# Preparing the patch planes of a two-block vision kernel: centred plane pairs in PSUM, rounded and subtracted from there

## The chip, the cores and the metric

The kernel runs on one Trainium2 chip with all 8 NeuronCores, one image per core and nothing exchanged between cores. The metric is the device time of the slowest core in microseconds (us); the number given for a kernel is the median of its runs.

## The reference, cut to what matters

```
x: (8, 256, 128, 128) float32                      # one image per core
# layer 0, on group-normalised x (32 groups of 8 channels)
z    = einsum('bchpwq,ocpq->bohw', gn(x) in 4x4 patches, w_embed) + b_embed   # 32x32 tokens, 256 channels
qkv  = z @ w_qkv.T + b_qkv                         # 8 heads of 32
attn = softmax(q*scale @ k.T + relative position bias)
out  = attn @ v @ w_proj.T + b_proj
x    = x + (each token expanded to a 4x4 patch by w_unembed) + b_unembed
# layer 1, a frequency gate on gn(x)
spectral = einsum('bchw,fhw->bcf', gn(x), four DCT planes)       # (u,v) in {0,1}x{0,1}
gate     = sigmoid(mean over f of w2 @ relu(w1 @ spectral))
x        = x + gn(x) * gate
```

Matrix products that need more than one rounded operand are made as three: high x high, high x low, low x high, where "high" is a value rounded to TensorE's fp32r form and "low" is the rest, value minus high.

## The kernel before

Channels are cut into two halves of 128, which lie on the partitions; a whole image (2 x 16384 values for each partition) lies in `image`. One program is written for each engine, and the engines meet at semaphores; every engine works strictly in the order of its program.

**The opening.** The image is loaded in sixteen pieces. VectorE takes statistics of 512 values at a time (`x_stats`, 32 for each channel half) and makes the group mean of the first half; the bias table is made beside it.

**The embed stage.** 32 steps e. A step takes one channel half `ch`, one row p of the 4x4 patch, two neighbouring columns q and q+1 of the patch, and half of the tokens (`nh`): 2 x 512 values for each partition, of which each column's lie 4 values (16 bytes) apart in `image`. Steps 0 to 15 are of the first channel half, 16 to 31 of the second. A step has three parts:
- ScalarE (L584) writes the centred values, rounded, as the high part of a slot of `x_split`. There are three slots, so it waits until TensorE has used the slot three steps before (`embed_mm`).
- VectorE (L794), in two instructions of 512 values, makes the low part: image minus mean minus high.
- TensorE (L1056) multiplies: 2 columns x 2 output halves x 3 products, 12 matmuls of 128x512, into PSUM tiles 0 and 1.

Between the steps lie the weights: ScalarE's `embed_weight_high` (L571), and the low parts, ten on VectorE (`weight_low`, L741) and six on GpSimd (L442, L444), at steps set by `weights_after`. VectorE also does the second channel half's statistics in steps 0 to 12 (`STATS_AFTER`), its aggregate, mean and variance after steps 12 to 14.

**The row sums for the gate.** The four DCT sums of x itself are made from chunks of 8 image rows. There are 16 chunks n for each channel half. A chunk is four GpSimd instructions of 1024 values (L485, L489, L491, L508, `take_rows`). The first six are read from `image`, as the attention overwrites it later; chunks 6 to 15 are loaded again by GpSimd's own queue (L280), those from 16 on by SyncE's queue, each after GpSimd is done with chunk n-2. VectorE does the last three chunks of the second half itself (`ROWS_ON_VECTOR`), in ten instructions between the steps 16 to 30 and four folds after step 31 (`row_operation`, `row_fold`), with sums in the two idle PSUM tiles; so GpSimd has 29 chunks.

**After it.** q, k and v are made, and the attention runs over 64 tiles (scores, bias and minimum on VectorE L890, exponential on ScalarE L650, transposes on TensorE L1128, high and low parts L635 and L912, value products L1145). SyncE's queue has this order: loads of the last row chunks, then a wait for the last score (`score_mm`), four loads of x back into `image` (`load_x_again`, L392), a wait for `spec_x` (the row sums of x, folded on VectorE in `spec_of_x`), and the loads of `basis`, `mlp1`, `mlp2` (L398 to L400). The expansion (L1214, L955) needs the image again, and its third group waits for products with `basis` (`z2_sums`). Then come the gate and the stores.

```
            sp.wait_ge(s["score_mm"], TILES)
            for i in range(PT):
                load_x_again(i)
            sp.wait_ge(s["spec_x"], 9)
            sp.dma_start(basis[:, :, :], a["basis"]).then_inc(s["gate_in"], 16)
```

Of the kernel before, what the change touches and what calls it, by code (L numbers as in the profile page):

```python
# [22 lines left out]
C, H, W = 256, 128, 128  # L23
# [36 lines left out]
STATS_AFTER = [2] * 6 + [3] * 6 + [2]  # L60
STATS_DONE_AT = len(STATS_AFTER) - 1

# [16 lines left out]
def build(nc, a, plane_sums):  # L79
# [11 lines left out]
    with ctx:  # L91
# [52 lines left out]
        def sb(name, shape, dt=f32):  # L144
# [3 lines left out]
        r = region([("late_3", [128, 2, 512], f32r)], [("row_part", [128, ROWS, W], f32)],  # L148
                   [("ident_r", [128, 128], f32r)])
        late_parts, row_part, ident_r = [r["late_3"]], r["row_part"], r["ident_r"]  # L150
# [37 lines left out]
        spec_part = vec[:, 64:68]  # L188
# [6 lines left out]
        row_sums = [ps[:, :].rearrange("c (r w) -> c r w", w=W) for ps in (PS[2], banks)]  # L195
# [6 lines left out]
        for name in (  # L202
# [8 lines left out]
            "bq_done relu_done tab_done xh_done wh_done wq_done z_done high_done vh_done late_high exp_done "  # L211
# [6 lines left out]
            "row_step row_fold spec_link spec_done zf_done gate_link gate_done fin_dve "  # L218
# [82 lines left out]
        def _(sp):  # L301
# [95 lines left out]
            sp.wait_ge(s["spec_x"], 9)  # L397
# [135 lines left out]
        def _(act):  # L533
# [164 lines left out]
        def _(dve):  # L698
# [31 lines left out]
            def x_dev(ch):  # L730
                dve.wait_ge(s["gm_mm"], ch + 1)
                group_dev(slice(ch, ch + 1), score_ps[:, ch:ch + 1], "dev_done", 5 * ch)

            def x_veps(ch):
                dve.wait_ge(s["gv_mm"], ch + 1)
                nc.vector.tensor_scalar(veps[:, ch:ch + 1], score_ps[:, 2 + ch:3 + ch], GN_EPS, None, ALU.add)\
# [22 lines left out]
            def row_products(i, u):  # L759

# [578 lines left out]
```

## Time and profile before

| | |
|---|---|
| median of 3 runs | 662.36 us (659.63 to 666.36) |
| span of the profiled execution, slowest core (core 3) | 669.6 us |
| spans of the eight cores in it | 653.0 to 669.6 us |
| busy: PE, DVE, ACT, POOL | 73%, 84%, 43%, 52% |
| instructions | 6374 |

PE is TensorE's matmuls, PEld its weight loads, DVE VectorE, ACT ScalarE, POOL GpSimd, SP SyncE; SPq is SyncE's queue. The profile shows the slowest core of one execution. That execution has its span alone as a time of its own: 669.6 us, 7.2 above the median of the timed runs.

### The profile page before, as it was taken

The numbers are of one execution on the slowest core, as the hardware profiler recorded it, in microseconds if no ns is written. First come the engines' busy times: TensorE is split into PE (matmuls) and PEld (weight loads), VectorE is DVE, ScalarE is ACT, GpSimd is POOL, SyncE is SP. The second block draws the span as 40 slices with busy tenths as digits, with TensorE's granted clock in tenths as the row PEclk, the third lists the DMA queues.
The fourth block names the chain that finished last, engine by engine and source line by source line (L and its number), as shares of the span: only waits on it lengthen the run. The fifth ranks groups of instructions, "written<-read, shape, count | busy, mean of one in ns | idle before, by whom it ended". The sixth has DMA issues, their size and how long they took to land.

```text
span 669.6 us, 6374 instructions; the slowest of 8 cores (653.0 to 669.6 us)
## 1 busy us (share of the span) xinstructions
PE 489.9 (73%) x2268; PEld 374.6 (56%) x2268; DVE 559.6 (84%) x578; ACT 290.7 (43%) x346; POOL 347.9 (52%) x189
## 2 busy tenths in 40 slices
PE   8789786647366689999995999989298878882000
PEld 3136565435254456899994998886286556662000
DVE  5989999999999956898899899997259999997600
ACT  5586446232232115788883888863000010000900
POOL 7923776999999998002889988911001121100000
PEclk9898777666667698888886889999779999996555
DMA  8998733031312159367335254149975610100899
GB/s 223 328 341 241 142 60 63 2 76 34 89 36 56 39 139 230 87 147 189 91 76 121 64 122 92 32 112 242 234 194 149 175 34 31 32 16 0 320 353 330
DMA packets 68191, 89.44 MB, mean 134 GB/s; under 512 B 20088, under 2 KB 53176, under 8 KB 64056
## 3 DMA queue, kind: packets, MB, share of 16 engines
q1 hardware_dynamic: 65760, 78.88, 42.4%
q10 hardware_dynamic: 960, 4.92, 3.2%
q0 software_dynamic: 1440, 5.24, 3.0%
q8 instruction: 18, 0.29, 0.2%
q14 instruction: 13, 0.11, 0.1%
HBM read 65.83 MB, written 18.97 MB: 127 GB/s over the span
## 4 chain that ended last, share of the span: by engine, by line
DVE 44%; PE 25%; issue 7%; SPq 6%; DMA 6%; ACT 5%; ACTq 1%; POOL 0%; POOLq 0%; DVEq 0%
DVE x_split L794 19%; PE wide L1128 7%; PE banks L1145 7%; DVE bn L942 6%; DVE image L955 6%; PE wide L1116 5%; SPq L392 4%; DMA image<-in_x 4%; DVE bn L716 3%; DVE w_low L741 3%; ACT image L693 2%; DVE row_part L763 2%; ACT pt_high L635 2%; DVE pt_low L912 2%; SPq L398 1%
## 5 line engine op out<-in xcount | busy, mean ns | idle before, releaser
L1056 PE MATMUL wide<-x_split,w_high 128*128 128x512 f32 x256 | 106.8, 507 | 66.8 <-DVE x_split L794 64.9
L794 DVE SCALAR_TENSOR_TENSOR x_split<-image,vec,x_split 128x512 fp32r<-128x512 f32 x64 | 135.4, 2157 | 0.9 <-ACT x_split L584 0.9
L584 ACT ACTIVATE x_split<-image,vec 128x1024 fp32r<-128x1024 f32 x32 | 69.9, 2187 | 100.2 <-PE wide L1056 97.9
L1056 PEld LDWEIGHTS wide<-x_split,w_high 128*128 128x128 f32 x256 | 61.1, 251 | 92.8 <-DVE x_split L794 80.8
L1214 PE MATMUL wide<-z,w_high 128*128 128x512 f32 x256 | 83.6, 408 | 17.5 <-DVE image L955 17.3
L525 POOL TENSOR_TENSOR w_low<-w_raw,w_high 128x512 fp32r<-128x512 f32 x14 | 18.0, 1292 | 136.2 <-ACT w_high L655 136.2
L912 DVE TENSOR_TENSOR pt_low<-wide,pt_high 128x1024 fp32r<-128x1024 f32 x64 | 78.1, 1222 | 12.4 <-ACT pt_high L635 12.4
L890 DVE CUSTOM_DVE_ANT_0 logit<-wide,bias 128x1024 f32<-128x1024 f32 x64 | 77.8, 1216 | 7.4 <-PE wide L1116 7.4
L650 ACT ACTIVATE prob<-logit,neg_max 128x1024 f32<-128x1024 f32 x64 | 73.4, 1148 | 13.7 <-DVE neg_max L890 13.7
L1128 PE MATMUL wide<-consts,prob 128*128 128x128 f32 x512 | 76.7, 300 | 2.7 <-DVE pt_low L912 2.4
L635 ACT ACTIVATE pt_high<-wide 128x1024 fp32r<-128x1024 f32 x64 | 65.3, 1020 | 25.1 <-PE banks L1145 24.9
L508 POOL TENSOR_TENSOR dct_sums<-dct_sums,x_rows 128x1024 f32<-128x1024 f32 x27 | 72.1, 2669 | 0.2
L1145 PE MATMUL banks<-pt_high,v 128*128 128x256 f32 x256 | 69.8, 302 | 1.2 <-DVE attended L902 1.2
L1145 PE MATMUL banks<-pt_low,v 128*128 128x256 f32 x256 | 69.3, 300 | 0.0
L1128 PEld LDWEIGHTS wide<-consts,prob 128*128 128x128 f32 x512 | 64.0, 152 | 8.1 <-ACT prob L650 4.7
L955 DVE SCALAR_TENSOR_TENSOR image<-wide,vec,image 128x1024 f32<-128x1024 f32 (+1 forms) x34 | 65.9, 1948 | 2.6 <-PE wide L1214 2.6
L489 POOL TENSOR_TENSOR dct_sums<-dct_sums,x_rows 128x1024 f32<-128x1024 f32 x27 | 66.7, 2471 | 0.4
L1214 PEld LDWEIGHTS wide<-z,w_high 128*128 128x128 f32 x256 | 46.3, 190 | 36.4 <-DVE image L955 26.8
L942 DVE BATCH_NORM_STATS2 bn<-image 128x6 f32<-128x512 f32 x64 | 66.1, 1087 | 0.0
L1056 PE MATMUL wide<-x_split,w_low 128*128 128x512 f32 x128 | 61.9, 483 | 0.0
L491 POOL TENSOR_TENSOR x_rows<-x_rows,consts 128x1024 f32<-128x1024 f32 x27 | 58.3, 2160 | 2.1
L1116 PE MATMUL wide<-k_stack,q_stack 96*128 96x512 f32 x128 | 51.4, 486 | 8.8 <-DVE neg_max L890 8.8
(156 smaller groups left out, 791.5 us busy)
## 6 DMA issues: line engine op xcount, KB each, us to landing
image<-in_x SPq DMA_DIRECT2D x16, 1024.0 KB, 21.2
image<-in_x SPq DMA_DIRECT2D x8, 2048.0 KB, 17.3
x_out<-image SPq DMA_DIRECT2D x16, 1024.0 KB, 18.2
x_rows<-in_x SPq DMA_DIRECT2D x13, 512.0 KB, 5.1
x_rows<-in_x POOLq DMA_DIRECT2D x10, 512.0 KB, 5.0
bias<-bias_windows ACTq DMA_DIRECT2D x20, 240.0 KB, 7.0
w_raw<-in_w_embed SPq DMA_DIRECT2D x16, 256.0 KB, 4.3
w_raw<-in_w_unembed SPq DMA_DIRECT2D x16, 256.0 KB, 3.0
```

The costliest lines, as they stand in the source:

```text
L635: nc.scalar.activation(pt_at(pt_high, t - 2), turn_ps[t % 2][:, :].rearrange("m (k n) -> m k n", k=8), ACT.Identity).then_inc(s["pth_done" ...
L650: nc.scalar.activation(prob[:, t % 2, :], logit[:, t % 2, :], ACT.Exp, bias=mn[:, t:t + 1], scale=-1.0, accum_out=total[:, t:t + 1]).then_ ...
L794: ins = nc.vector.scalar_tensor_tensor(x_split(e)[:, 1, j, :].rearrange("c (h w) -> c h w", w=WP_), planes[:, ch, p, q + j, 16 * nh:16 * n ...
L890: nc.vector.tensor_tensor_reduce(out=logit[:, t % 2, :], in0=score_ps[:, :], in1=bias[:, h % 2, off:off + N], scale=1.0, scalar=3.0e38, op ...
L912: nc.vector.tensor_tensor(pt_at(pt_low, t - 2), turn_ps[t % 2][:, :].rearrange("m (k n) -> m k n", k=8), pt_at(pt_high, t - 2).bitcast(f32 ...
L942: ins = nc.vector.bn_stats(bn[:, 8 * p + 2 * q + i, :], planes[:, oh, p, q, 16 * i:16 * i + 16, :])
L955: nc.vector.scalar_tensor_tensor(at, un_ps[g % 2][:, 512 * first:512 * last + 512].rearrange("c (h w) -> c h w", w=WP_), b_un[:, oh:oh + 1 ...
L1056: ins = nc.tensor.matmul(PS[oh][:, 512 * nh:512 * nh + 512], parts[wt][:, q, 128 * oh:128 * oh + 128], x_split(e)[:, xt, q, :], start=e in ...
L1116: ins = nc.tensor.matmul(score_ps[:, 512 * mh:512 * mh + 512], q_stack[0:96, h, 128 * nt:128 * nt + 128], k_stack[0:96, h, 512 * mh:512 * ...
L1128: ins = nc.tensor.transpose(turn_ps[t % 2][:, 128 * mt:128 * mt + 128], prob[:, t % 2, 128 * mt:128 * mt + 128], ident)
L1145: ins = nc.tensor.matmul(o_ps[u % 2][:, :], v[:, mt, VW * h:VW * h + 128], part[:, u % 2, mt, :], start=mt == 0 and part is pt_high, stop= ...
L1214: ins = nc.tensor.matmul(un_ps[g % 2][:, 512 * nh:512 * nh + 512], parts[wt][:, ch, g % 2, :], z2[:, zt, ch, 512 * nh:512 * nh + 512], sta ...
```

## The change

The two idle PSUM tiles (wide2 and banks) become two buffers `centred_ps`. For each step ScalarE writes the centred values, unrounded, into one of them in a single instruction; both its access patterns run over h, w and, innermost, the two neighbouring columns, so that the reads go in pairs of adjacent values and the writes go in turn to the two halves (two PSUM banks) of the tile. The high part is a contiguous copy of that tile to `x_split`, made by ScalarE in the steps 1, 3, 5, 7, 9, 11, 13 and by VectorE in the other 25. The low part is one VectorE subtraction of 1024 values, tile minus high. ScalarE's gather of step e waits for the low part of step e-2.

As the tiles are taken, VectorE's row work goes: GpSimd gets all 32 chunks. The group sums of the second channel half use column 0 of the two tiles between two of their uses, after waits; the sum for `b_proj` moves from step 11 to the end of the stage. The statistics finish at step 11, the mean is made after step 14, the variance after step 15, and two weights move from the steps 15 and 16 to 16 and 17.

```diff
-STATS_AFTER = [2] * 6 + [3] * 6 + [2]
+STATS_AFTER = [2] * 4 + [3] * 8
+HIGH_ON_ACT = (1, 3, 5, 7, 9, 11, 13)
-ROWS_ON_VECTOR = 3
-ROW_OPS_AFTER = (16, 17, 20, 21, 22, 24, 25, 28, 29, 30)
-LOADS = 2 * ROW_LOADS - ROWS_ON_VECTOR
+LOADS = 2 * ROW_LOADS
...
-        row_sums = [ps[:, :].rearrange("c (r w) -> c r w", w=W) for ps in (PS[2], banks)]
+        centred_ps = [ps[:, :].rearrange("c (q n) -> c q n", q=2) for ps in (PS[2], banks)]
...
+        def group_ps(ch, what):
+            if ch == 0:
+                return PS[0][:, what:what + 1]
+            return centred_ps[(STATS_DONE_AT + what) % 2][:, 0, 0:1]
...
-            moved = {0: 0, 1: 1, 4: 7, 8: 15, 9: 16}
+            moved = {0: 0, 1: 1, 4: 7, 8: 16, 9: 17}
...
-            sp.wait_ge(s["spec_x"], 9)
+            sp.wait_ge(s["spec_x"], 8)
...
 # ScalarE, step e
-                if e == 2:
+                act.wait_ge(s["dev_done"], 5 * (ch + 1))
+                if e == 1:
                     table_rows(TAB_STEPS - 2)
-                if e == 3:
                     table_rows(TAB_STEPS - 1)
-                act.wait_ge(s["dev_done"], 5 * (ch + 1))
-                if e >= 3:
-                    act.wait_ge(s["embed_mm"], e - 2)
-                nc.scalar.activation(x_split(e)[:, 0, :, :].rearrange("c q (h w) -> c q h w", w=WP_),
-                                     planes[:, ch, p, q:q + 2, 16 * nh:16 * nh + 16, :], ACT.Identity,
-                                     bias=negm[:, ch:ch + 1]).then_inc(s["xh_done"], 1)
+                    act.wait_ge(s["tab_done"], TAB_STEPS)
+                if e >= 2:
+                    act.wait_ge(s["xl_done"], e - 1)
+                if e == STATS_DONE_AT + 4:
+                    act.wait_ge(s["dev_done"], 10)
+                if e == STATS_DONE_AT + 5:
+                    act.wait_ge(s["veps_done"], 2)
+                nc.scalar.activation(centred_ps[e % 2].rearrange("c q (h w) -> c h w q", w=WP_),
+                                     planes[:, ch, p, q:q + 2, 16 * nh:16 * nh + 16, :].rearrange("c q h w -> c h w q"),
+                                     ACT.Identity, bias=negm[:, ch:ch + 1]).then_inc(s["c_done"], 1)
+                if e in HIGH_ON_ACT:
+                    act.wait_ge(s["c_done"], e + 1)
+                    if e >= 3:
+                        act.wait_ge(s["embed_mm"], e - 2)
+                    nc.scalar.activation(x_split(e)[:, 0, :, :], centred_ps[e % 2], ACT.Identity)\
+                        .then_inc(s["xh_act"], 1)
...
 # VectorE, step e (row_products, row_add, row_operation, row_fold are gone)
-                dve.wait_ge(s["xh_done"], e + 1)
-                for j in range(2):
-                    ins = nc.vector.scalar_tensor_tensor(
-                        x_split(e)[:, 1, j, :].rearrange("c (h w) -> c h w", w=WP_),
-                        planes[:, ch, p, q + j, 16 * nh:16 * nh + 16, :], mean[:, ch:ch + 1],
-                        x_split(e)[:, 0, j, :].bitcast(f32).rearrange("c (h w) -> c h w", w=WP_), ALU.subtract, ALU.subtract)
-                ins.then_inc(s["xl_done"], 1)
+                dve.wait_ge(s["c_done"], e + 1)
+                if e in HIGH_ON_ACT:
+                    dve.wait_ge(s["xh_act"], HIGH_ON_ACT.index(e) + 1)
+                else:
+                    if e >= 3:
+                        dve.wait_ge(s["embed_mm"], e - 2)
+                    on_vector += 1
+                    nc.vector.tensor_copy(x_split(e)[:, 0, :, :], centred_ps[e % 2]).then_inc(s["xh_dve"], 1)
+                    if e < len(STATS_AFTER):
+                        x_stats(1, done)
+                    dve.wait_ge(s["xh_dve"], on_vector)
+                nc.vector.tensor_tensor(x_split(e)[:, 1, :, :], centred_ps[e % 2], x_split(e)[:, 0, :, :].bitcast(f32),
+                                        ALU.subtract).then_inc(s["xl_done"], 1)
...
-                if e == STATS_DONE_AT + 1:
+                if e == STATS_DONE_AT + 3:
                     x_dev(1)
-                if e == STATS_DONE_AT + 2:
+                if e == STATS_DONE_AT + 4:
                     x_veps(1)
-                if e in ROW_OPS_AFTER:
-                    row_operation(ROW_OPS_AFTER.index(e))
...
-            row_fold(0)
             dve.wait_ge(s["embed_mm"], SUBS)
             nc.vector.tensor_scalar(z[:, 1, :], PS[1][:, :], b_embed[:, 1:2], None, ALU.add).then_inc(s["z_dve"], 1)
-            row_fold(1)
...
 # TensorE, after the matmuls of step e
                 if e == STATS_DONE_AT:
+                    pe.wait_ge(s["xl_done"], STATS_DONE_AT + 3)
                     x_group_mean(1)
                 if e == STATS_DONE_AT + 1:
+                    pe.wait_ge(s["xl_done"], STATS_DONE_AT + 4)
                     x_group_var(1)
-                if e == 11:
+                if e == SUBS - 2:
+                    pe.wait_ge(s["xl_done"], SUBS - 1)
...
-            pe.wait_ge(s["row_fold"], 2)
+            pe.wait_ge(s["bp_done"], 1)
```

## Rows read from the trace of the kernel before

**Rows 1.** The chain of work that ended last, by line, share of the span.

```profile
DVE x_split L794 19%; PE wide L1128 7%; PE banks L1145 7%; DVE bn L942 6%; DVE image L955 6%; PE wide L1116 5%; SPq L392 4%; DMA image<-in_x 4%; DVE bn L716 3%; DVE w_low L741 3%; ACT image L693 2%; DVE row_part L763 2%; ACT pt_high L635 2%
```

**Rows 2.** Costliest groups: shapes, count, busy us, mean ns, idle before, releaser.

```profile
L794 DVE SCALAR_TENSOR_TENSOR x_split<-image,vec,x_split 128x512 fp32r<-128x512 f32 x64 | 135.4, 2157 | 0.9 <-ACT x_split L584 0.9
L584 ACT ACTIVATE x_split<-image,vec 128x1024 fp32r<-128x1024 f32 x32 | 69.9, 2187 | 100.2 <-PE wide L1056 97.9
L912 DVE TENSOR_TENSOR pt_low<-wide,pt_high 128x1024 fp32r<-128x1024 f32 x64 | 78.1, 1222 | 12.4 <-ACT pt_high L635 12.4
L635 ACT ACTIVATE pt_high<-wide 128x1024 fp32r<-128x1024 f32 x64 | 65.3, 1020 | 25.1 <-PE banks L1145 24.9
```

**Rows 3.** Line 794: shortest, median, longest ns, first and last start.

```profile
L794 DVE SCALAR_TENSOR_TENSOR x_split<-image,vec,x_split x64: 1130/2264/3533, 39.7 to 232.2; 128x512 fp32r<-128x512 f32 x64
```

**Rows 4.** Groups of VectorE and of GpSimd between 110 and 240 us.

```profile
L794 DVE SCALAR_TENSOR_TENSOR x_split<-image,vec,x_split 128x512 fp32r<-128x512 f32 x32 | 88.8, 2815 | 0.0
L741 DVE SCALAR_TENSOR_TENSOR w_low<-w_raw,vec,w_high 128x512 fp32r<-128x512 f32 x8 | 19.1, 2383 | 0.1
...
L829 DVE TENSOR_SCALAR z<-wide,vec 128x1024 f32<-128x1024 f32 x1 | 1.3, 1284 | 0.7 <-PE wide L1056 0.7
...
L508 POOL TENSOR_TENSOR dct_sums<-dct_sums,x_rows 128x1024 f32<-128x1024 f32 x12 | 36.3, 3029 | 0.0
L489 POOL TENSOR_TENSOR dct_sums<-dct_sums,x_rows 128x1024 f32<-128x1024 f32 x12 | 30.4, 2531 | 0.2
L491 POOL TENSOR_TENSOR x_rows<-x_rows,consts 128x1024 f32<-128x1024 f32 x11 | 27.3, 2486 | 0.9
L485 POOL TENSOR_TENSOR x_rows<-x_rows,consts 128x1024 f32<-128x1024 f32 x8 | 20.5, 2562 | 0.3 <-DMA x_rows<-in_x 0.3
```

**Rows 5.** Groups of GpSimd between 310 and 440 us.

```profile
L489 POOL TENSOR_TENSOR dct_sums<-dct_sums,x_rows 128x1024 f32<-128x1024 f32 x12 | 28.7, 2388 | 0.1
L508 POOL TENSOR_TENSOR dct_sums<-dct_sums,x_rows 128x1024 f32<-128x1024 f32 x12 | 28.6, 2387 | 0.1
L485 POOL TENSOR_TENSOR x_rows<-x_rows,consts 128x1024 f32<-128x1024 f32 x12 | 22.8, 1898 | 12.6 <-DMA x_rows<-in_x 12.3
L491 POOL TENSOR_TENSOR x_rows<-x_rows,consts 128x1024 f32<-128x1024 f32 x12 | 22.8, 1898 | 0.9
```

**Rows 6.** Other groups: VectorE's statistics; ScalarE's final pass and embed weights.

```profile
L716 DVE BATCH_NORM_STATS2 bn<-image 128x6 f32<-128x512 f32 x64 | 39.9, 683 | 5.1 <-DMA image<-in_x 5.1
...
L693 ACT ACTIVATE image<-image,vec 128x2048 f32<-128x2048 f32 x8 | 16.0, 2081 | 1.0 <-DVE vec L1001 1.0
...
L571 ACT ACTIVATE w_high<-w_raw,vec 128x512 fp32r<-128x512 f32 x16 | 11.5, 728 | 3.9 <-POOL vec L449 3.9
```

**Rows 7.** Stretches: length, PE, PEld, DVE, ACT, POOL busy (count), PE clock, DMA.

```profile
58.50:68.50 10.00, 9.98 (x36) 7.49 (x36) 10.00 (x12) 8.00 (x5) 3.42 (x3) 0.81 0.64 190
150.00:155.00 5.00, 5.00 (x12) 3.73 (x12) 5.00 (x2) 0.00 (x0) 4.72 (x3) 0.50 0.08 29
```

**Rows 8.** GpSimd in order of time: start, us, line, operation, idle before.

```profile
107.16 2.45 POOL L485 TENSOR_TENSOR x_rows<-image,consts 128x1024 f32<-128x1024 f32 x1
...
243.05 1.90 POOL L485 TENSOR_TENSOR x_rows<-x_rows,consts 128x1024 f32<-128x1024 f32 x1 [0.76 <-DMA x_rows<-in_x]
...
268.74 0.73 POOL L502 TENSOR_TENSOR dct_rows<-dct_sums 128x256 f32<-128x256 f32 x1
313.72 1.90 POOL L480 TENSOR_TENSOR dct_sums<-x_rows,consts 128x1024 f32<-128x1024 f32 x1 [44.25 <-DMA x_rows<-in_x]
...
436.96 0.73 POOL L502 TENSOR_TENSOR dct_rows<-dct_sums 128x256 f32<-128x256 f32 x1
```

**Rows 9.** In order of time: ScalarE's z, SyncE's row loads, its loads of x.

```profile
237.96 1.11 ACT L595 ACTIVATE z<-wide,vec 128x1024 f32<-128x1024 f32 x1 [18.02 <-PE wide L1056]
...
306.19 111.86 SPq L280 DMA_DIRECT2D x_rows<-in_x  x13
...
441.18 26.33 SPq L392 DMA_DIRECT2D image<-in_x  x4
```

More of the change, by code:

```diff
@@ L731, in x_dev @@
                 dve.wait_ge(s["gm_mm"], ch + 1)
-                group_dev(slice(ch, ch + 1), score_ps[:, ch:ch + 1], "dev_done", 5 * ch)
+                group_dev(slice(ch, ch + 1), group_ps(ch, 0), "dev_done", 5 * ch)
             def x_veps(ch):
                 dve.wait_ge(s["gv_mm"], ch + 1)
-                nc.vector.tensor_scalar(veps[:, ch:ch + 1], score_ps[:, 2 + ch:3 + ch], GN_EPS, None, ALU.add)\
+                nc.vector.tensor_scalar(veps[:, ch:ch + 1], group_ps(ch, 1), GN_EPS, None, ALU.add)\
                     .then_inc(s["veps_done"], 1)
@@ L756, in _ @@
             x_veps(0)
-            def row_products(i, u):
-                k = ROW_LOADS - ROWS_ON_VECTOR + i
-                src = image_rows(1, k) if u == 0 else row_sums[0] if i == 0 else row_part[:, :, :]
-                return nc.vector.tensor_tensor(row_part[:, :, :] if i else row_sums[u], src, row_weights(k)[u], ALU.mult)
-            def row_add(u):
-                return nc.vector.tensor_tensor(row_sums[u], row_sums[u], row_part[:, :, :], ALU.add)
-            def row_operation(n):
-                if n:
-                    dve.wait_ge(s["row_step"], n)
-                else:
-                    dve.wait_ge(s["tab_done"], TAB_STEPS)
-                    dve.wait_ge(s["bp_done"], 1)
-                i, kind = (0, n) if n < 2 else ((n - 2) // 4 + 1, (n - 2) % 4)
-                ins = row_products(i, kind) if i == 0 else row_add(kind // 2) if kind % 2 else row_products(i, kind // 2)
-                ins.then_inc(s["row_step"], 1)
@@ L778, in row_fold @@
-            def row_fold(u):
-                dve.wait_ge(s["row_step"], len(ROW_OPS_AFTER))
-                for vv in range(2):
-                    if u or vv:
-                        dve.wait_ge(s["row_fold"], 2 * u + vv)
-                    nc.vector.tensor_tensor_reduce(
-                        out=row_part[:, :, :], in0=row_sums[u], in1=cos_w[:, vv, :].unsqueeze(1).broadcast_to([128, ROWS, W]),
-                        scale=1.0, scalar=0.0, op0=ALU.mult, op1=ALU.add,
-                        accum_out=spec_part[:, 2 * u + vv:2 * u + vv + 1]).then_inc(s["row_fold"], 1)
@@ L802, in _ @@
                 if e < len(STATS_AFTER):
-                    for i in range(done, done + STATS_AFTER[e]):
+                    for i in range(done + (e not in HIGH_ON_ACT), done + STATS_AFTER[e]):
                         x_stats(1, i)
@@ L807, in _ @@
                     x_aggregate(1)
-                if e == STATS_DONE_AT + 1:
+                if e == STATS_DONE_AT + 3:
                     x_dev(1)
-                if e == STATS_DONE_AT + 2:
+                if e == STATS_DONE_AT + 4:
                     x_veps(1)
-                if e in ROW_OPS_AFTER:
-                    row_operation(ROW_OPS_AFTER.index(e))
-                if e == 15:
-                    dve.wait_ge(s["bp_mm"], 1)
-                    nc.vector.tensor_tensor(b_proj, score_ps[:, 8:10], b_proj, ALU.add).then_inc(s["bp_done"], 1)
+            dve.wait_ge(s["bp_mm"], 1)
+            nc.vector.tensor_tensor(b_proj, score_ps[:, 8:10], b_proj, ALU.add).then_inc(s["bp_done"], 1)
             def head_bias(which, half):
@@ L860, in spec_of_x @@
                             .then_inc(s["spec_x"], 1)
-                if ch == 1:
-                    dve.wait_ge(s["spec_x"], 8)
-                    nc.vector.tensor_tensor(spec[:, 1, :], spec[:, 1, :], spec_part, ALU.add).then_inc(s["spec_x"], 1)
             def spread_total(half):
@@ L976, in _ @@
             dve.wait_ge(s["y_mm"], 1)
-            dve.wait_ge(s["spec_x"], 9)
+            dve.wait_ge(s["spec_x"], 8)
             y_of = PB[1][:, 0:8].rearrange("p (o f) -> p o f", f=4)
```

20 lines of the change are left out of this document (7 added, 13 removed).

## The prediction

> **What bounds the kernel now.** I read the chain that ended last first [rows 1]: the largest single share, 19%, is VectorE's line 794, the low parts of the embed stage, and the same engine adds the weights' low parts (3%) and the row products (2%). Then the groups [rows 2]: line 794 waited 0.9 us in all, so in this stage VectorE is never out of work, while ScalarE's gather (L584) sat 97.9 us idle for TensorE, which in turn is late because of VectorE. The stage runs from the first gather, some 2 us ahead of the 39.7 of [rows 3], to z at 237.96 [rows 9]: 200.5 us for 32 steps. It has two halves, split where GpSimd goes on with its third row chunk, right after the second channel half's statistics, at 107.2 [rows 8]: 69.7 us for the steps 0 to 15 and 130.8 us for 16 to 31, 8.2 us a step.
>
> Why the second half is so slow is in the durations: an instruction of line 794 takes 1.13 us at its best and 3.5 at its worst [rows 3], and its mean is 2.82 us where GpSimd is busy without a break [rows 4]. GpSimd's own four operations, too, take 2.53, 3.03, 2.56 and 2.49 us there, 10.6 together, and only 2.39, 2.39, 1.90 and 1.90, 8.6 together, in the attention [rows 4, 5]. What differs is VectorE's diet: in the attention it reads one operand from PSUM, and line 912 keeps 1.22 us for 1024 values [rows 2] beside a busy GpSimd. So two SBUF inputs on VectorE and GpSimd's work stretch each other; one input from PSUM does not.
>
> **The change, VectorE.** Removed: 2 x 2.82 = 5.6 us a step in the second half, and the ten row operations and four folds. Added: for each step one subtraction of 1024 values, tile minus high, the form of line 912, 1.22 us; and in 25 steps one copy from PSUM. No copy of this form is in the trace; its nearest rows are z's addition from PSUM, 1.28 us for 1024 [rows 4], and L912's 1.22. I take 1.28. The eight weight parts of the second half still read two SBUF operands: 8 x 2.38 = 19.0. Sum of the second half: 16 x (1.22 + 1.28) + 19.0 = 59.0, 3.7 us a step; with some 0.2 for the two dependent steps (copy, then subtraction of what was copied) 3.9, or 62 us.
> First half: 16 x 1.22 + 9 copies x 1.28 + 32 statistics x 0.68 [rows 6] + some 3 for two weight parts and the aggregate = 56 us, after the first gather: 37.5 + 2.2 + 56 = 96. The means are now made after step 14 and the variance after step 15, each with a ScalarE gather that waits for it: I add two exposed gathers and the small operations, 7 us: 103, against 107.2. Statistics finish a step sooner, and may meet loads still on the way; it is a few us at most and in the 7.
>
> **ScalarE.** The gather's price is the unknown. It reads pairs of neighbours in place of single values 16 bytes apart, and writes the pair to two banks. Below, a contiguous pass costs 2.08 us for 2048 values, 1.04 for 1024 [rows 6]; the present gather with its stepped reads 2.19 [rows 2]. Above: if the alternating write costs the same factor of 2.1 once more, 4.6 us. I take 2.2, the row it is nearest to. ScalarE then has 2.2 + 7/32 x 1.02 (high parts, as L635) + 0.5 x 0.73 (weights, [rows 6]) = 2.8 us a step, below VectorE's 3.9: it is hidden, and also costs nothing at 1.04. With the two tiles the loop of gather, copy, subtraction is (2.2 + 1.3 + 1.2 + 0.3)/2 = 2.5 us a step, hidden too. If that cover is gone, ScalarE sets the pace itself (first rival).
> The Trainium skill, page Advanced Engine Details and Errata, sections SBUF Cachelines and PSUM Cachelines, has a rule for each side: reads need at least two hits on a 16-byte line, which the pair gives, so 1.04 us; and in PSUM every two consecutive elements should be contiguous, which the alternating write breaks. By the first the sum stays as it is; by the second the first rival below comes about.
>
> **TensorE.** Its 12 matmuls take 3.3 us in a stretch without gaps at a granted clock of 0.81, mostly the upper level of 2.4 GHz, and 5.0 us at 0.50, that is 1.2 GHz [rows 7]. In the second half the clock now falls after gaps of some us in its work. At 3.9 us a step it would have short gaps only, as in the first half; I take 3.3, hidden. The moved b_proj sums stand ahead of its last step: step 31 and they come after VectorE's end, some 5 us; before, 3 us stood there.
>
> **Sum of the stage.** 103 + 5 (gather 16 and the first weight's low part, both of which wait for the new mean and scale) + 62 + 5 = 175, against 238: 63 us earlier. The folds after the stage lay beside z and TensorE's q and k products; they give nothing more.
>
> **GpSimd and SyncE's queue: what is late next.** The attention would end 63 us earlier, with SyncE's reload of x at 441.2 - 63 = 378 in place of 441.2 [rows 9]. But SyncE must first issue the last row chunk, and there are now three more. First channel half: before, 107.2 to 269.5 (268.7 + 0.7) = 162.3 us [rows 8]. Of these, twelve chunks up to 243 lose up to 10.6 - 8.6 = 2.0 us each, 24 in all; VectorE's work with two SBUF inputs falls from nearly all of its time to 19 of 72 us, so I take three quarters, 18; and the waits for loads rise from 0.3 us to the 0.8 at 243.05 [rows 8] or more, 6 us over ten loads. It starts at 103: 103 + 162.3 - 12 = 253. SyncE gets to the row loads at 306.2 - 63 = 243 [rows 9], so the first is there by then and the idle 44 us [rows 8] go. Second half: before, thirteen chunks took 313.7 to 437.7 = 124 us; three more at (8.6 + 1.0 of waits, 12.3 over twelve [rows 5]) = 9.6 make 153. End: 406. SyncE's last row load came at 306.2 + 111.9 = 418.1, 19.6 before GpSimd's end; now at 386.5. That is after 378. So the reload starts at 386.5 in place of 441.2: 54.7 us gained of the 63, and 8 stay behind GpSimd.
> Next comes the wait for the row sums of x: GpSimd's end 406, and four folds on VectorE, up to 2 us each: 412. SyncE is through with its four reloads at 386.5 + 26.3 = 413 [rows 9]; it does not bind. From there everything is as before.
>
> **Forecast.** 669.6 - 55 = 615 for the profiled execution. That one lay 7.2 us above the median; its stages are the same ones, and I carry the difference over: 662.4 - 55 = 607 us.
>
> **Rivals.**
> 1. *The alternating write is dear (4.6 us).* ScalarE's sum: 32 x 4.6 + 7 x 1.02 + 16 x 0.73 + 5 for gaps = 171; the stage ends at 37.5 + 171 + 11 (the middle and the end) = 220, 18 us gained: 644. For it: any 16-byte step costs twice here, 2.19 against 1.04. Against: those rows are all of SBUF.
> 2. *Slower than before, ScalarE's gather at over 5.1 us.* The same sum reaches the present 200.5 at (200.5 - 11 - 7.1 - 11.7 - 5)/32 = 5.2 us for a gather. At 6.6, three times the stepped read, it gives +46: 708. Nothing in the trace writes so, hence it can't be ruled out, but no row of ScalarE costs over 2.2 ns a value.
> 3. *TensorE stays at the lower level.* 16 x 5.0 = 80 in place of 62 in the second half: the stage ends at 193, 45 us gained and GpSimd not felt: 617. For it: 5.0 us at 0.50 is what the second half shows now. Against: it shows it behind gaps that go.
> 4. *GpSimd is not relieved,* as another load (the weight parts, the statistics, fewer gaps in the DMA) holds it: its first half takes 162 + 3 and the chain ends 15 us later: 40 gained, 622.
> 5. *GpSimd is faster than I count,* so the embed stage alone sets the gain of 63: 599.
> 6. *The pair read brings nothing:* this is within my forecast, since the gather at 2.2 is hidden.
>
> **Chances.** Forecast (600 to 613) 0.47; rival 3 0.15; rival 4 0.13; rival 5 0.11; rival 1 0.08; rival 2 0.04; something small of both signs (within 1%, about what a measurement of this kernel can tell from none) 0.02. The range takes in the forecast and the rivals 3, 4 and 5: 595 to 628, 0.86 less their edges. Faster by over 1%: 0.94; within 1%: 0.02; slower: 0.04.
>
> **What would show it.** In the changed kernel's groups: subtraction near 1.22 us and copy near 1.28, whatever GpSimd does; the gather between 1.0 and 2.3; GpSimd's four operations near 8.8 us in the embed stage. In order of time: z near 175, GpSimd without a pause from the first to the second channel half, its end near 406 with SyncE's reload right behind the last row load rather than behind the last score. The chain that ended last should run through GpSimd's rows in the attention. It would be wrong if the gather shows over 4 us, if TensorE's clock is near 0.5 in the second half, or if the attention itself stretches.

## The result, and the profile after

| | median | range | ratio to before, 95% interval |
|---|---|---|---|
| before, same runs | 664.36 us | 659.63 to 675.32 | |
| changed kernel | 598.07 us | 596.64 to 603.17 | 0.902 (0.894 to 0.910) |
| changed kernel, again with the second group below | 598.62 us | 596.24 to 601.99 | 0.900 (0.894 to 0.906) |

The gain is 66 us, where 55 were forecast and 607 us given. The time lies in the range of 595 to 628, below the forecast's own 600 to 613. The profiled execution spans 594.8 us on its slowest core. Some executions of every kernel run a few per cent slower, one half of the chip at a lower granted clock; medians and ranges are of all executions, ratios of the others alone.

First the costliest groups of the two engines that share the work, between 105 and 175 us (line, engine, operation, tiles, shapes, count; busy us, mean ns; idle before):

```profile
L754 DVE SCALAR_TENSOR_TENSOR w_low<-w_raw,vec,w_high 128x512 fp32r<-128x512 f32 x6 | 12.6, 2106 | 0.0
L786 DVE TENSOR_TENSOR x_split<-wide,x_split 128x1024 fp32r<-128x1024 f32 x7 | 8.6, 1225 | 0.2
...
L782 DVE CAST x_split<-banks 128x1024 fp32r<-128x1024 f32 x7 | 8.5, 1212 | 0.0
...
L492 POOL TENSOR_TENSOR dct_sums<-dct_sums,x_rows 128x1024 f32<-128x1024 f32 x8 | 19.5, 2439 | 0.1
L511 POOL TENSOR_TENSOR dct_sums<-dct_sums,x_rows 128x1024 f32<-128x1024 f32 x8 | 19.0, 2379 | 0.0
L494 POOL TENSOR_TENSOR x_rows<-x_rows,consts 128x1024 f32<-128x1024 f32 x7 | 13.6, 1948 | 0.5
L488 POOL TENSOR_TENSOR x_rows<-x_rows,consts 128x1024 f32<-128x1024 f32 x5 | 9.5, 1898 | 0.0
```

Against [rows 4]: a step's low part was 2 x 2.82 us and is 1.22, the copy is 1.21, and GpSimd's four operations are 8.7 us in place of 10.6. Then the gather (shortest, median, longest ns; first and last start):

```profile
L591 ACT ACTIVATE wide<-image,vec x16: 1169/1238/1298, 36.9 to 142.0; 128x1024 f32<-128x1024 f32 x16
```

1.24 us in place of 2.19 [rows 2]. Stretches of the stage (length; PE, PEld, DVE, ACT, POOL busy; granted clock; DMA share, GB/s):

```profile
60.00:80.00 20.00, 19.28 (x72) 15.17 (x71) 20.00 (x27) 11.06 (x12) 12.81 (x9) 0.81 0.75 192
80.00:100.00 20.00, 17.63 (x69) 14.11 (x68) 16.75 (x21) 10.76 (x11) 15.19 (x9) 0.81 0.43 77
...
120.00:140.00 20.00, 19.25 (x73) 15.44 (x72) 19.83 (x16) 8.82 (x8) 19.18 (x11) 0.81 0.29 79
140.00:160.00 20.00, 18.58 (x69) 14.00 (x68) 10.84 (x11) 3.71 (x3) 19.20 (x11) 0.81 0.41 103
```

TensorE is now busy for over nine tenths outside the stretch from 80 to 100, at a steady 0.81, and VectorE is done before it: its last subtraction begins at 147.8, TensorE's last step ends at 155.9. The gap at 80 to 100 is the hand-over to the second channel half. What came of the rest, in order of time (ScalarE, GpSimd and SyncE's queue):

```profile
155.93 1.11 ACT L608 ACTIVATE z<-wide,vec 128x1024 f32<-128x1024 f32 x1 [10.25 <-PE wide L1034]
```
```profile
93.30 0.58 POOL L452 TENSOR_TENSOR vec<-vec 128x1 f32<-128x1 f32 x1 [4.57 <-DVE vec L749]
...
238.65 0.74 POOL L505 TENSOR_TENSOR dct_rows<-dct_sums 128x256 f32<-128x256 f32 x1
239.47 1.90 POOL L483 TENSOR_TENSOR dct_sums<-x_rows,consts 128x1024 f32<-128x1024 f32 x1
...
379.15 1.05 POOL L505 TENSOR_TENSOR dct_rows<-dct_sums 128x256 f32<-128x256 f32 x1
```
```profile
227.97 131.35 SPq L283 DMA_DIRECT2D x_rows<-in_x  x16
359.37 26.46 SPq L395 DMA_DIRECT2D image<-in_x  x4
385.87 8.64 SPq L401 DMA_DIRECT2D basis<-in_basis  x1
```

z stands 82 us earlier than in [rows 9]; GpSimd goes from one channel half to the other without the 44 us pause of [rows 8]; and SyncE's reload of x follows its last row load within 0.1 us (227.97 + 131.35 = 359.32). The matmuls of the scores show that the attention was done before:

```profile
L1095 PE MATMUL wide<-k_stack,q_stack x128: 387/472/920, 174.0 to 355.1; 96*128 96x512 f32 x128
```

The last score ends at about 355.5, so 3.9 us of waiting for GpSimd are left. The chain of waits puts it the other way, since it follows whatever came last:

```profile
POOL dct_sums L511 11%; POOL x_rows L488 9%; POOL dct_sums L492 9%; DVE image L935 7%; DVE bn L922 7%; POOL x_rows L494 7%; DMA x_rows<-in_x 5%; SPq L395 4%; DMA image<-in_x 4%; DVE bn L729 3%; ACT image L706 2%; DVE x_split L786 2%; DVE x_
```

39% GpSimd in all, which is 232 us: a reader who took that for what GpSimd costs would be wrong by a factor of about six; the experiments measure it.

### The profile page after: what moved, and what is told of

It is laid out like the page before. It is cut to its first block, busy times and chain, and to the rows that moved or that the text cites. A ratio compares the mean times of both kernels' runs of the same rounds, so it can differ in the third digit from the quotient of the medians.

```text
span 594.8 us, 6407 instructions; the slowest of 8 cores (572.2 to 594.8 us)
## 1 busy us (share of the span) xinstructions
PE 477.1 (80%) x2268; PEld 365.5 (61%) x2268; DVE 475.0 (80%) x552; ACT 269.5 (45%) x353; POOL 346.3 (58%) x201
## 4 chain that ended last, share of the span: by engine, by line
POOL 39%; DVE 23%; DMA 11%; issue 7%; SPq 7%; PE 4%; ACT 3%; ACTq 0%; POOLq 0%; DVEq 0%
POOL dct_sums L511 11%; POOL x_rows L488 9%; POOL dct_sums L492 9%; DVE image L935 7%; DVE bn L922 7%; POOL x_rows L494 7%; DMA x_rows<-in_x 5%; SPq L395 4%; DMA image<-in_x 4%; DVE bn L729 3%; ACT image L706 2%; DVE x_split L786 2%; DVE x_split L782 2%; SPq L401 1%; PE wide L1193 1%
## 5 line engine op out<-in xcount | busy, mean ns | idle before, releaser
L1193 PE MATMUL wide<-z,w_high 128*128 128x512 f32 x256 | 94.2, 454 | 13.5 <-DVE image L935 10.0
L1034 PE MATMUL wide<-x_split,w_high 128*128 128x512 f32 x256 | 90.4, 438 | 6.9 <-DVE x_split L786 3.7
L935 DVE SCALAR_TENSOR_TENSOR image<-wide,vec,image 128x1024 f32<-128x1024 f32 (+1 forms) x34 | 70.9, 2093 | 8.0 <-PE wide L1193 8.0
L1107 PE MATMUL wide<-consts,prob 128*128 128x128 f32 x512 | 69.6, 281 | 8.0 <-DVE pt_low L892 7.7
L1193 PEld LDWEIGHTS wide<-z,w_high 128*128 128x128 f32 x256 | 54.4, 223 | 33.7 <-DVE image L935 21.2
L492 POOL TENSOR_TENSOR dct_sums<-dct_sums,x_rows 128x1024 f32<-128x1024 f32 x30 | 72.5, 2418 | 0.4
L511 POOL TENSOR_TENSOR dct_sums<-dct_sums,x_rows 128x1024 f32<-128x1024 f32 x30 | 72.0, 2401 | 0.2
L1034 PEld LDWEIGHTS wide<-x_split,w_high 128*128 128x128 f32 x256 | 54.3, 217 | 22.4 <-DVE x_split L786 10.8
L1107 PEld LDWEIGHTS wide<-consts,prob 128*128 128x128 f32 x512 | 58.6, 144 | 15.2 <-ACT prob L663 12.7
L1193 PE MATMUL wide<-z,w_low 128*128 128x512 f32 x128 | 56.3, 439 | 0.0
L668 ACT ACTIVATE w_high<-w_raw 128x512 fp32r<-128x512 f32 x16 | 9.9, 631 | 101.7 <-DMA w_raw<-in_w_unembed 97.2
L1034 PE MATMUL wide<-x_split,w_low 128*128 128x512 f32 x128 | 55.3, 432 | 0.0
L1124 PEld LDWEIGHTS banks<-pt_high,v 128*128 128x128 f32 x256 | 50.2, 196 | 8.1 <-issue 5.9
```

What stands on the lines that cost most here:

```text
L492: added = step(nc.gpsimd.tensor_tensor(dct_sums[:, 0, :, :], dct_sums[:, 0, :, :], rows, ALU.add))
L511: step(nc.gpsimd.tensor_tensor(dct_sums[:, 1, :, :], dct_sums[:, 1, :, :], x_rows[:, n % 2, :, :], ALU.add))
L935: nc.vector.scalar_tensor_tensor(at, un_ps[g % 2][:, 512 * first:512 * last + 512].rearrange("c (h w) -> c h w", w=WP_), b_un[:, oh:oh + 1 ...
L1034: ins = nc.tensor.matmul(PS[oh][:, 512 * nh:512 * nh + 512], parts[wt][:, q, 128 * oh:128 * oh + 128], x_split(e)[:, xt, q, :], start=e in ...
L1107: ins = nc.tensor.transpose(turn_ps[t % 2][:, 128 * mt:128 * mt + 128], prob[:, t % 2, 128 * mt:128 * mt + 128], ident)
L1124: ins = nc.tensor.matmul(o_ps[u % 2][:, :], v[:, mt, VW * h:VW * h + 128], part[:, u % 2, mt, :], start=mt == 0 and part is pt_high, stop= ...
```

## The experiments

The kernels ran in three groups, each on one chip: the first four, the four after them (the changed kernel again, small rows, low part from the image, nine resident chunks), and the last four. "Before" was 664.6, 671.6 and 662.7 us in the three groups, so ratios are compared rather than times. The edits are cut to what matters ("..." stands for lines left out).

**29 chunks on GpSimd** (the last three left out).
```diff
-LOADS = 2 * ROW_LOADS
+LOADS = 2 * ROW_LOADS - 3
```


> The changed kernel with 29 row chunks in place of 32 on GpSimd; the last three chunks of the second channel half are left out of the gate's sums. In the changed kernel's trace GpSimd's rows hold the reload of x (359.4 us) back behind the last row load, while the last score was done at about 355.5. Theory (near tie): only those 4 us are to be had, since the attention is next: about 594 us, and the reload starts right after the last score. Rival (GpSimd sets the end, as its 39% of the chain say): three chunks of 8.8 us come off, 26 us: about 572 us. Second rival (GpSimd hidden altogether): no difference, 598 us.

Measured: 587.31 us, ratio 0.881 (0.876 to 0.887), 11 us below the changed kernel by the medians and 0.02 of before, or 14 us, by the ratios: between the theory and its rival. On all eight cores the reload starts right behind the last score; on the slowest, SyncE's queue has it 21 us after its last row load:

```profile
334.68 0.33 SPq L283 DMA_DIRECT2D x_rows<-in_x  x1
356.56 25.95 SPq L395 DMA_DIRECT2D image<-in_x  x4
```

Not all of that is the chunks' doing. On this core the reload starts 2.8 us earlier than on the changed kernel's slowest (359.37), as the theory says. Another 6.6 us lie behind the reload, which the chunks don't touch (228.8 us to the end in place of 235.4): in the expansion this core was granted 0.96 and that one 0.79. Between cores of like clock the chunks are worth more than the theory's 4 us: on those granted 0.86 to 0.88 the reload starts at 355 us in the mean in place of 361, on those at 0.90 and above at 350 in place of 363 (the changed kernel again, below).

**The row work alone moved to GpSimd** (kernel before).
```diff
-LOADS = 2 * ROW_LOADS - ROWS_ON_VECTOR
+LOADS = 2 * ROW_LOADS
...
-                if e in ROW_OPS_AFTER:
-                    row_operation(ROW_OPS_AFTER.index(e))
...
-            row_fold(0)
-            row_fold(1)
```


> The kernel before with one part of the change alone: all 32 chunks on GpSimd, no row work on VectorE; the gather and the low parts as before. VectorE is rid of some 18 us of the stage, so the attention would end about 13 us earlier, at 428. Theory (GpSimd becomes what is late): SyncE gets to the row loads at about 293, GpSimd's second half takes 153 us in place of 124 and ends near 453, and the reload starts near 433.5 in place of 441.2: about 656 us. Rival (what counts is VectorE's relief): 13 to 18 us gained, about 648 us. Rival on the other side: three more chunks come on top of the end, slower, about 675 us.

Measured: 661.02 us, ratio 0.991 (0.987 to 0.995). This part of the change is worth 1%, as the theory's 656 us is of 662.4. In the profiled execution, the fastest of the twelve (654.2 us), z stands at 221.8 (16 us earlier) and the last score ends near 417.7. The last row load ends at 421.0 with the reload at 421.1, so GpSimd takes back 3.4 us of what VectorE gave, where the theory had 5.5. Before's cores at a like clock (0.87) start the reload at 429 to 435, some 8 to 14 us later; the medians differ by 4 us only, and what takes the rest is not shown. The row work is not where the gain is.

**The gather in the old order.**
```diff
-  activation(centred_ps[e % 2].rearrange("c q (h w) -> c h w q", w=WP_),
-             planes[:, ch, p, q:q + 2, 16 * nh:16 * nh + 16, :].rearrange("c q h w -> c h w q"), ...
+  activation(centred_ps[e % 2].rearrange("c q (h w) -> c q h w", w=WP_),
+             planes[:, ch, p, q:q + 2, 16 * nh:16 * nh + 16, :], ...
```


> The changed kernel with the gather in the old order, one column after the other: single values 16 bytes apart are read, and each half of the tile is written contiguously. Theory: the gather costs 2.2 us again in place of 1.24 but is hidden behind TensorE's 3.3 us a step in both halves of the stage, except at the start and where the second channel half's mean and scale are waited for (two or three gathers bare): 2 to 5 us slower than the changed kernel, 600 to 603 us. Rival (the pairs are where the gain is): 32 x 0.95 = 30 us come back, about 628 us.

Measured: 604.52 us, ratio 0.907 (0.901 to 0.913), against 0.902 and 0.900 of the changed kernel: a difference of about 4 us, as the theory says, though the intervals overlap and the time itself lies above its 600 to 603. The gather's group:

```profile
L591 ACT ACTIVATE wide<-image,vec x16: 2076/2108/2137, 37.8 to 144.3; 128x1024 f32<-128x1024 f32 x16
```

0.87 us a step are 28 us of ScalarE, and they moved z from 155.9 to 156.4 only, though this core was granted 0.98 in the stage and that one 0.81. What they did move is the second channel half's scale, 98.0 in place of 93.3, and with it GpSimd.

**GpSimd's row instructions cut to 8 values, kernel before** (the row sums are left out in effect; waits and loads stay).
```diff
-  tensor_tensor(rows, src, weight[0], ALU.mult)
+  cut = (slice(None), slice(0, 1), slice(0, 8))
+  tensor_tensor(rows[cut], src[cut], weight[0][cut], ALU.mult)
...                                                    # and the three others alike
```


> The kernel before, with GpSimd's four row instructions of each chunk after the first cut to 8 values in place of 1024, so its row sums are left out in effect while all waits and loads stay. Theory (two SBUF inputs on VectorE and GpSimd's work stretch each other): line 794 falls from a mean of 2.16 us to 1.15 and the weights' low parts from 2.4 to 0.75; TensorE sets the pace of the stage at some 3.4 us a step, z stands near 160 us in place of 238, and the time is about 590 us: nearly the whole gain of the change, without the change. Rival (the low parts are slow by themselves, the reads stepping 16 bytes): line 794 stays above 1.9 us and the time within 10 us of 664.

Measured: 577.40 us, ratio 0.869 (0.862 to 0.876). VectorE's groups over the whole kernel:

```profile
L795 DVE SCALAR_TENSOR_TENSOR x_split<-image,vec,x_split 128x512 fp32r<-128x512 f32 x64 | 75.8, 1229 | 1.3 <-ACT x_split L585 1.2
...
L742 DVE SCALAR_TENSOR_TENSOR w_low<-w_raw,vec,w_high 128x512 fp32r<-128x512 f32 x10 | 7.5, 749 | 0.2
```

With nothing of the change made and GpSimd quiet, the old low parts take 1.23 us in place of 2.16 [rows 2], z stands at 158.3, and the kernel is faster than the changed one. The slow stage was the two engines stretching each other, and not the loads, which stay in this run. This run also drops GpSimd's chain, so it is not the contention's price alone.

**The changed kernel again,** for the spread between groups.

> The changed kernel unaltered, as the measure for the kernels of this call: chips differ in the clock that they grant, and the 11 us between it (598) and the kernel with 29 chunks (587) may be that as much as the three chunks. Theory (near tie): 590 to 598 us, the reload of x behind the last row load, the last score up to 10 us before it. Rival (GpSimd sets the end by far): 598 us or more, the last score over 15 us before the reload.

Measured: 598.62 us, ratio 0.900 (0.894 to 0.906). On core 2 of this execution, whose granted clock was 0.901, SyncE's queue and the matmuls of the scores show:

```profile
366.53 25.57 SPq L395 DMA_DIRECT2D image<-in_x  x4
```
```profile
L1095 PE MATMUL wide<-k_stack,q_stack x128: 388/467/797, 165.5 to 343.8; 96*128 96x512 f32 x128
```

Here the last score is done near 344.2 and the reload waits 22 us for GpSimd. Over the eight cores of this execution the wait runs from 3.6 to 22.3 us: 3.6 to 5.7 on the four that were granted 0.83 to 0.87, and 4.7, 11.1, 15.2 and 22.3 on the four at 0.90 to 0.92. So the near tie is mostly one of the cores that are granted less clock, while GpSimd holds most of the others, and there three chunks can give more than 4 us.

**Small rows in the changed kernel** (the same cut).

> The changed kernel, with GpSimd's four row instructions of each chunk after the first cut to 8 values in place of 1024, so the row sums are left out in effect while all waits and loads stay. Theory: line 786 and the copies stay at 1.22 and 1.21 us, as one input from PSUM does not meet GpSimd; only the weights' low parts fall, from 2.1 to 0.75 us, and TensorE keeps the stage at 3.3 us a step. The reload starts right after the last score: 5 to 15 us below the changed kernel of this call, near 582 us, a little above the kernel before without its row work (577). Rival (GpSimd still slows VectorE's PSUM instructions): they fall below 1.15 us and the time by 25 us or more.

Measured: 579.03 us (562.27 to 585.39), without a ratio. In five of the six executions some cores were granted 0.77 to 0.88; in the one with 0.92 to 0.93 on every core it took 562.3 us, where the changed kernel with 0.90 to 0.91 on every core took 598.4. These 36 us are not the theory's 5 to 15 but the 25 or more of its rival; in the durations the theory is right. VectorE's groups of the whole kernel:

```profile
L787 DVE TENSOR_TENSOR x_split<-banks,x_split 128x1024 fp32r<-128x1024 f32 x16 | 19.5, 1218 | 1.7 <-ACT x_split L599 1.4
L755 DVE SCALAR_TENSOR_TENSOR w_low<-w_raw,vec,w_high 128x512 fp32r<-128x512 f32 x10 | 7.4, 743 | 1.8 <-ACT w_high L575 1.8
```

Line 786's form (787 here) stays at 1.218 us and the copy at 1.22 with GpSimd quiet; the weights' low parts fall to 0.743. The one-PSUM-input instructions do not feel GpSimd. z stood at 152.2, 4 us earlier.

What the theory left out stands in the attention. There VectorE folds the first channel half's row sums (`spec_of_x`, four instructions of 128 values for each partition, both inputs in SBUF). One of them in the changed kernel, and one here:

```profile
268.76 2.31 DVE L840 CUSTOM_DVE_ANT_0 dump<-dct_rows,consts 128x128 f32<-128x128 f32 x1
```
```profile
265.24 0.29 DVE L841 CUSTOM_DVE_ANT_0 dump<-dct_rows,consts 128x128 f32<-128x128 f32 x1
```

Beside GpSimd the four take 6.4 to 8.5 us on the eight cores of the changed kernel, here 1.2. With z some 4 to 5 us sooner that is what separates the last scores on cores granted 0.87: 342.1 to 344.5 here, 352.6 to 356.6 in the changed kernel. So GpSimd's row work still costs the changed kernel twice: by two-SBUF-input instructions left on VectorE, and by the wait of the reload. And with GpSimd quiet in both, the changed kernel is still some 14 us below the kernel before (562.3 against 576.7 to 577.4, all cores at 0.92 or 0.93, though on two chips): that much of the gain is not contention.

**The low part from the image again.**
```diff
-                nc.vector.tensor_tensor(x_split(e)[:, 1, :, :], centred_ps[e % 2], x_split(e)[:, 0, :, :].bitcast(f32),
-                                        ALU.subtract).then_inc(s["xl_done"], 1)
+                for j in range(2):     # the two instructions of the kernel before: planes, mean, high part
+                    ins = nc.vector.scalar_tensor_tensor(...)
```


> The changed kernel with its low part made as before, by two instructions that read image and high part, both in SBUF; gather, tile and copy stay. Theory (the input from PSUM is what frees VectorE): line 794's form takes 2.8 us again beside GpSimd; with a copy of 1.2 the second half takes 16 x (5.6 + 1.2) + 19 = 128 us, z stands near 228 us and the time is near 655 us, GpSimd's four operations near 10.6 us in the stage. Rival (the whole from fewer instructions and row work gone): the two low parts take 2 x 1.3, z near 170, about 605 us.

Measured: 672.61 us, ratio 1.004 (0.999 to 1.011). The whole gain is gone. Between 120 and 232 us:

```profile
L787 DVE SCALAR_TENSOR_TENSOR x_split<-image,vec,x_split 128x512 fp32r<-128x512 f32 x32 | 74.5, 2368 | 0.6
L754 DVE SCALAR_TENSOR_TENSOR w_low<-w_raw,vec,w_high 128x512 fp32r<-128x512 f32 x8 | 20.9, 2611 | 0.0
```
```profile
L511 POOL TENSOR_TENSOR dct_sums<-dct_sums,x_rows 128x1024 f32<-128x1024 f32 x10 | 30.5, 3046 | 0.0
L492 POOL TENSOR_TENSOR dct_sums<-dct_sums,x_rows 128x1024 f32<-128x1024 f32 x10 | 25.5, 2551 | 0.2
L494 POOL TENSOR_TENSOR x_rows<-x_rows,consts 128x1024 f32<-128x1024 f32 x10 | 24.4, 2437 | 0.8
L488 POOL TENSOR_TENSOR x_rows<-x_rows,consts 128x1024 f32<-128x1024 f32 x7 | 18.0, 2571 | 0.0
```

Both engines are stretched again (GpSimd's four at 10.6 us), z stands at 232.7 and GpSimd ends at 453.6. The one subtraction that reads the tile is the change; gather, tile, copies and row work without it are in sum worth nothing. It does two things. A step's two old instructions take 4.7 us here and 2.5 with GpSimd quiet (2 x 1.23, above), where the one subtraction takes 1.22: 2.3 us a step are the stretching, 1.2 the instructions themselves. It is the two inputs in SBUF and not the stepped read that is stretched, as the weights' low parts, which are read in one piece, show: 2.61 us here, 2.11 in the changed kernel, 0.74 with GpSimd quiet.

**Nine resident chunks,** an attempt to shorten GpSimd's chain.
```diff
-LOADS_RESIDENT = 6
+LOADS_RESIDENT = 9
```


> The changed kernel with nine row chunks in place of six read straight from the image, so that GpSimd issues three loads fewer (0.9 us each with its wait) and waits for fewer landings; q has to wait for chunk 8, which GpSimd reaches at about 151 us, before q is made at 162. Theory (GpSimd's chain is what is late, by 4 to 15 us): 3 to 6 us below the changed kernel of this call. Rival (the attention is what is late): no difference. Rival on the other side: the wait for chunk 8 holds q and the attention, slower by 1 to 5 us.

Measured: 601.31 us, ratio 0.904 (0.898 to 0.911): nothing gained. GpSimd's waits for landings, summed on the profiled core, rose from 11.8 us in the changed kernel of this group to 15.4 (in the mean of the eight cores from 11.0 to 12.5), though three loads fewer are made:

```profile
L488 POOL TENSOR_TENSOR x_rows<-x_rows,consts 128x1024 f32<-128x1024 f32 x22 | 41.8, 1901 | 15.4 <-DMA x_rows<-in_x 15.4
```

**Row work ahead of the scale.**
```diff
                 if k > 1:
                     add_second(n - 1)
+                if n == 2:
+                    rstd_x(1)
...
-            rstd_x(1)
```


> The changed kernel with the first two row instructions of GpSimd's chunk 2 (1.9 and 2.4 us) ahead of the second channel half's scale, in the 4.6 us that GpSimd stood idle there. Theory (GpSimd's chain is late by 4 to 22 us on every core): all of GpSimd's later work comes 4 us earlier, the reload of x too, 3 to 5 us below the changed kernel, about 594 us. Rival (as with nine resident chunks: the landings of loads eat what GpSimd gains): no difference. Rival on the other side: the scale comes later and with it the second half of the stage, slower by 1 to 3 us.

Measured: 595.81 us, ratio 0.8991 (0.8977 to 0.9005). The changed kernel's own ratios are 0.900 and 0.902 with wider intervals that hold this one. It is the fastest full kernel of the study by its median; that it is faster than the changed kernel is not shown. On its eight cores the reload starts at 356.4 to 369.7 us, no earlier than in the changed kernel (356.1 to 366.5), as the scale came later (96.7 on the profiled core, where 93.3 and 95.7 stood) and the landings were waited for all the same.

**All high parts on VectorE.**
```diff
-HIGH_ON_ACT = (1, 3, 5, 7, 9, 11, 13)
+HIGH_ON_ACT = ()
```


> The changed kernel with all 32 high parts copied by VectorE, none by ScalarE. Theory (VectorE and TensorE are level in the first half, and GpSimd's start hangs on it): seven copies of 1.2 us more on VectorE, the second channel half's scale 5 to 8 us later, GpSimd's chain and the reload as much later: 603 to 606 us. Rival (the first half has slack at TensorE and the loads): within 2 us of the changed kernel, 599.

Measured: 603.45 us, ratio 0.910 (0.908 to 0.912), 5 us above the changed kernel and within the theory's figures. The scale stood at 100.7, 7 us later, z at 161.6. VectorE does set the pace of the first half, and ScalarE's seven copies are worth their place.

**Two variants for the gather's price.** In both the result is not the reference's.
Pairs read, written one behind the other:
```diff
-                nc.scalar.activation(centred_ps[e % 2].rearrange("c q (h w) -> c h w q", w=WP_),
+                nc.scalar.activation((PS[2], banks)[e % 2][:, :].rearrange("c (h w q) -> c h w q", w=WP_, q=2),
```


> One look at the gather's price. The changed kernel, with pairs read as it does but written one behind the other in the tile, so the tokens stand in another order and the result isn't the reference's. Theory (pairs remove the price of the stepped read; the alternating write costs a little): the gather takes 1.04 to 1.10 us in place of 1.24. Rival (the read of pairs is what is left of the price): 1.24 as it is.

Read in one piece, written in turn:
```diff
-                                     planes[:, ch, p, q:q + 2, 16 * nh:16 * nh + 16, :].rearrange("c q h w -> c h w q"),
+                                     image[:, ch, 1024 * (e % 16):1024 * (e % 16) + 1024].rearrange("c (h w q) -> c h w q", w=WP_, q=2),
```


> One look at the gather's price from the other side. The changed kernel reading 1024 values in one piece, written in turn to the two halves of the tile as it does; the planes embedded are not the reference's. Theory (the alternating write costs a little): 1.2 us. Rival (it is free, and the pair read costs the 0.2 us): 1.04 us. A third: both cost something, between them.

The profiled core of each, in this order:

```profile
L591 ACT ACTIVATE wide<-image,vec x16: 1171/1193/1302, 36.8 to 142.5; 128x1024 f32<-128x1024 f32 x16
```
```profile
L591 ACT ACTIVATE wide<-image,vec x16: 1099/1119/1121, 37.3 to 140.3; 128x1024 f32<-128x1024 f32 x16
```

In the same group the kernel with all high parts on VectorE gathers as the changed one does, pairs in turn, in 1.19 us. So taking the alternation away gives nothing (1.19), and taking the pairs away gives 0.07 (1.12). Alternating between the banks is next to free; it costs at most the 0.08 by which 1.12 lies above a contiguous pass from SBUF to SBUF, 1.04 [rows 6]. Neither theory had the numbers: the first was wrong on where the 0.2 comes from. The 1.24 of the changed kernel's profile is the same gather on cores of less clock: in the execution of the changed kernel again its median is 1.25 to 1.26 us on the four cores granted 0.80 or 0.81 in the stage and 1.19 on the four at 0.96 to 0.98. The times, one run each, are 597.4 and 596.8.

## Why the prediction was right, and where its sizes were off

**The bound and its cause: right.** VectorE bound the stage because GpSimd's work and two SBUF inputs stretch each other. The small rows in the kernel before (1.23 us, z at 158.3) and the low part from the image (ratio 1.004) show it from both sides. Some 14 us of the gain are there without it (small rows in both kernels).

**VectorE's new cost: right.** 1.22 for the subtraction and 1.21 for the copy, where 1.22 and 1.28 stood.

**ScalarE's gather: right that it is hidden, wrong in size.** I took 2.2 us, the row of the stepped read; it is 1.24. The rivals in which it is dear (4.6 and over 5.1) fell with it: the run in the old order shows 2.11 us with contiguous writes, so the price was the stepped read's, and for pairs the alternating write adds nothing. Of the Trainium skill's two rules (Advanced Engine Details and Errata, SBUF Cachelines and PSUM Cachelines) the first, that reads need at least two hits on a 16-byte line, holds in its direction: with pairs the 2.11 us falls to 1.19, with one contiguous run to 1.12. The second, that every two consecutive elements in PSUM should be contiguous, ScalarE's writes here do not show: 1.19 in turn, 1.19 one behind the other.

**The sum of the stage: the term that was mis-sized.** I gave 175, it is 155.9. In the first half I put 7 us for bare gathers on top of VectorE's full sum and reached 103; it is 93.3. In the second half I had VectorE at 3.9 us a step and 15 us more at the seams, 72 us in all; from 93.3 to 155.9 it is 62.6. The weights' low parts fell too (2.11, not 2.38), and VectorE got ahead, so that TensorE's 3.3 us a step set the pace. I had called those hidden.

**GpSimd next: right, and too dear.** That the reload would come right behind the last row load rather than behind the last score is what SyncE's queue shows. I had GpSimd's end at 406; it is 380.2. It started 10 us sooner, its first half took 146 us where I had 150, and its second 140.7 where I had 153, as only some chunks wait for a landing. The stage was off by 19 us and GpSimd by 26, and the gain came to 66 in place of 55. The 599 us of rival 5 are the number that came out, but not its mechanism: GpSimd still holds the reload on every core, by 3.5 to 22 us. That 598 lies in the stated range is owed to its lower edge, which was put there for this rival.

**"From there everything is as before": not on this core.** From the reload to the end it was 228.4 us in the profiled execution of before and is 235.4. The stretch with the expansion shows why, before and after:

```profile
485.00:597.00 112.00, 95.42 (x411) 71.53 (x411) 104.40 (x82) 7.88 (x13) 15.45 (x12) 0.96 0.36 96
```
```profile
403.00:515.00 112.00, 101.89 (x389) 77.58 (x388) 103.69 (x77) 7.89 (x13) 14.88 (x12) 0.79 0.37 96
```

The granted clock is 0.79, mostly the upper of the two levels (2.4 GHz) but less of it than the 0.96 of the same stage before. This goes with the core and not with the change: in before's own execution the two cores at 0.78 and 0.79 there took 237.2 and 236.4 us from the reload on, and in the changed kernel's the six at 0.97 to 0.99 took 216 to 229. Carrying the 7 us by which the first profile exceeded the median over as a constant was wrong too: between the profiled spans the gain is 74.8 us, between the medians 66.3. In before, the cores of a mean granted clock near 0.80 reached the reload at 441 us, those at 0.83 to 0.87 at 429 to 435; in the changed kernel all eight (0.82 to 0.88) do at 356 to 365, and not in the order of their clocks, as they wait for GpSimd.

**Rivals 3 and 4** did not come about: the clock stayed at 0.81 once the gaps were gone, and GpSimd was relieved to 8.7 us a chunk.

## What to carry to other kernels

Where VectorE and GpSimd work at once, look at what VectorE reads: here an instruction with two SBUF inputs and GpSimd's own stretched each other, one with an input from PSUM did not. Routing one operand through an idle PSUM tile can be worth more than the extra pass that fills it. And when two chains are nearly level, the chain of waits names only one of them; taking a part of it out tells what it costs, if cores of like clock are compared.

## What the runs showed of the hardware that was not expected

- VectorE's fold of 128 values for each partition, both inputs in SBUF, takes 0.29 us with GpSimd quiet and up to 2.31 beside its 1024-value instructions, eight times as long.
- ScalarE, 1024 values from SBUF to PSUM: 2.11 us for single values 16 bytes apart, 1.19 for pairs of neighbours, 1.12 for one contiguous run. For the pairs it made no difference whether the writes alternate between two banks.
- Stepped instructions took longer on cores granted less TensorE clock in the same execution, though they are not TensorE's: ScalarE's gather 1.25 to 1.26 us at 0.80 or 0.81 and 1.19 at 0.96 to 0.98; VectorE's stepped write and read of the expansion (L935) 2.19 at 0.79 and 2.04 at 0.97, and 2.18 and 2.03 in the kernel before. The cause was not tried.
- Loads of the same 512 KB that GpSimd waits for cost it 7 to 21 us in sum on different cores of one program (the one that reads in one piece); with three loads fewer the sum was not lower (11.0 and 12.5 us in the mean of the cores).
